# Layer one's tile 47 is taken up ahead of the last whole unit of statistics; ScalarE fetches 28 and 24 rows a tile in layers three and four

**Profiler page.** The page is one execution under the profiler, slowest core; times in us unless marked ns, Lnnn a source line. Parts: engine busy times, 40 slices in busy tenths (PEclk is TensorE's granted clock), DMA queues, the critical chain, the costliest instruction groups (busy, mean ns, idle before and its releaser), DMA issues.

```text
span 3830.1 us, 66912 instructions
## 1 busy us (share of the span) xinstructions
PE 2985.6 (78%) x12911; PEld 2238.1 (58%) x12911; DVE 1367.9 (36%) x3894; ACT 887.4 (23%) x2117; POOL 2876.9 (75%) x3052
## 2 busy tenths in 40 slices
PE   3667676666787777787788888989998878788787
PEld 2455565555565555555566666666666656566565
DVE  7787777767211211111122222222221222222221
ACT  4665555555100000000011111111111111111111
POOL 7777777777777777777777777777777777777775
PEclk7888888888878888888899999999998998999999
DMA  8444334444444444444444444444443444444443
GB/s 205 115 115 116 115 116 115 115 115 116 131 118 118 117 117 117 116 118 118 117 123 130 130 129 130 130 130 130 133 127 115 117 116 116 116 115 117 115 115 93
DMA packets 223352, 465.04 MB, mean 121 GB/s; under 512 B 70907, under 2 KB 119026, under 8 KB 222944
## 3 DMA queue, kind: packets, MB, share of 16 engines
q0 software_dynamic: 145728, 398.13, 36.3%
q10 hardware_dynamic: 50234, 44.73, 3.9%
q1 hardware_dynamic: 26982, 17.85, 1.9%
HBM read 428.44 MB, written 32.00 MB: 120 GB/s over the span
## 4 chain that ended last, share of the span: by engine, by line
POOL 72%; issue 23%; PE 2%; ACTq 1%; DVE 0%; DMA 0%; ACT 0%; POOLq 0%; DVEq 0%
POOL both L714 72%; PE ps L1439 1%; ACTq L856 1%; PE pB L474 1%; ACTq L891 0%; ACTq L851 0%; DMA both<-msg_dram,idx 0%; PE pB L475 0%; DVE ust L1123 0%; PE pB L507 0%; DMA idx_first<-in_src_dram 0%; PE ps L1406 0%; PE pA L467 0%; ACT tT L530 0%; ACT both L561 0%
## 5 line engine op out<-in xcount | busy, mean ns | idle before, releaser
L1439 PE MATMUL ps<-both,onehot 128*125 x7200 | 2017.8, 423 | 455.3 <-DMA both<-h_dram,idx 233.1
L1439 PEld LDWEIGHTS ps<-both,onehot 128*125 128x125 f32 x7200 | 1385.8, 206 | 923.4 <-issue 735.3
L714 POOL DMA_INDIRECT both<-h_dram,idx x1453 | 1373.7, 945 | 443.1 <-issue 442.5
L714 POOL DMA_INDIRECT both<-in_x_dram,idx x757 | 717.1, 947 | 230.8 <-issue 230.8
L714 POOL DMA_INDIRECT both<-msg_dram,idx x731 | 692.8, 948 | 223.0 <-issue 222.7
L1105 DVE SCALAR_TENSOR_TENSOR onehot<-dstf,bound,pI 128x2250 f32<-128x2250 f32 x200 | 511.6, 2558 | 41.8 <-issue 41.8
L530 ACT COPY tT<-pA 128x500 f32<-128x500 f32 (+1 forms) x200 | 104.0, 520 | 1479.0 <-PE pA L467 1199.4
L828 ACT ACTIVATE both<-both,usc 128x256 f32<-128x256 f32 x782 | 401.9, 588 | 28.7 <-DVE usc L1144 28.3
L585 DVE TENSOR_SCALAR aggn<-ps,rdeg 125x256 f32<-125x256 f32 x150 | 72.6, 484 | 808.5 <-PE ps L1439 806.8
L1123 DVE BATCH_NORM_STATS2 ust<-both 128x6 f32<-128x256 f32 x782 | 280.0, 412 | 148.4 <-DMA both<-in_x_dram,idx 98.9
L467 PE MATMUL pA<-ident,aggn 125*128 125x125 f32 x400 | 93.7, 323 | 273.6 <-DVE aggn L585 272.8
(11 more groups left out here) (172 smaller groups left out, 2103.4 us busy)
## 6 DMA issues: line engine op xcount, KB each, us to landing
both<-h_dram SPq DMA_DIRECT2D x4352, 1.0 KB
both<-h_dram ACTq DMA_DIRECT2D x2432, 1.0 KB
both<-in_x_dram SPq DMA_DIRECT2D x2176, 1.0 KB
both<-msg_dram SPq DMA_DIRECT2D x2176, 1.0 KB
both<-h_dram,idx POOLq DMA_INDIRECT x1453, 3.1
both<-in_x_dram,idx POOLq DMA_INDIRECT x757, 3.0
both<-msg_dram,idx POOLq DMA_INDIRECT x731, 3.7
h_dram<-Hs ACTq DMA_DIRECT2D x100, 112.0 KB
```

The source lines that it names most:

```text
L714: g.indirect_dma_start(ring[:, at:at + D], None, table, bass.IndirectOffsetOnAxis(idx[:, c:c + 1], 0))\
L1439: i = pe.matmul(ps[q][0:TN, 0:n], onehot[:, q, j, :], both[:, bass.ds(offs[j], n)], start=(j == 0 and (L == 0 or t >= HEADS)), stop=(j == ...
```

**Starting point.**

| | us |
|---|---|
| median of 3 runs | 3834.51 (3830.80 to 3835.28) |
| profiled execution, its own time | 3832.05 |
| its span in the profile | 3830.1 |
| TensorE matmuls busy | 2985.6 (78%) |
| VectorE busy | 1367.9 (36%) |
| ScalarE busy | 887.4 (23%) |
| GpSimd busy | 2876.9 (75%) |
| chain that ended last | GpSimd 72%, "issue" 23%, TensorE 2% |

**Computes.**

```python
h = relu(layernorm(x)); h[0] = mask_embed
for i in range(3):
    agg = segment_sum(h[src], dst) / deg
    z = bn_i(agg @ Wl[i] + b[i] + h @ Wr[i])
    h = (relu(z) if i != 2 else z) + h
x = x + h
f = relu(layernorm(x))                       # layer four
msg = two_layer_relu(f[src], W_rel[rel], b_rel[rel])
agg = segment_sum(msg, dst)
i, _, g, o = split(agg @ W_ih.T + b_ih + b_hh)
hn = sigmoid(o) * tanh(sigmoid(i) * tanh(g))
out = x + mlp3(hn)                           # two relu layers and W3, b3
```

**Patch.** ScalarE's row fetches are counted in rows instead of blocks of eight: 32 rows a tile in layer two as before, 28 in layer three (12, 8 and 8 at its three places) and 24 in layer four (12, 4 and 8), which gives layer three 9 chunks instead of 8 and layer four 8 instead of 5; GpSimd leaves these chunks out. In layer one, the unit of chunks 768 to 771 moves from tile 46's place to behind the scaling of tile 47's sum, on VectorE and on ScalarE. In layer four the first four gate activations wait for a semaphore of their own, the bias product of the last MLP layer comes ahead of its weight product, and behind the last tile seven products into a part of `pA` that nobody reads are put ahead of two MLP stages.

```diff
--- before.py
+++ after.py
@@ -44,22 +44,22 @@
 ROWS_EVERY, ROWS_FROM = 44, 70
 ROW_CHUNKS = list(range(ROWS_FROM, CHUNKS, ROWS_EVERY))
 NRC = len(ROW_CHUNKS)
-OWN_BLOCKS = {1: (1, 3), 2: (2, 1), 3: (1, 1)}
+OWN_ROWS = {1: (8, 24), 2: (12, 8, 8), 3: (12, 4, 8)}
 OWN_SLOTS = {1: 4, 2: 2, 3: 2}
 OWN_SEMS = 4
-BLOCK = 8
+LOAD = 16
 
 
 def own_last(L, m):
-    return ((m + 1) * P // BLOCK - 1) // sum(OWN_BLOCKS[L])
+    return ((m + 1) * P - 1) // sum(OWN_ROWS[L])
 
 
 def own_begin(L, m):
-    return m * P // BLOCK // sum(OWN_BLOCKS[L])
+    return m * P // sum(OWN_ROWS[L])
 
 
 def own_chunks(L):
-    every = ceil(P / BLOCK / sum(OWN_BLOCKS[L]) * PER_TILE)
+    every = ceil(P / sum(OWN_ROWS[L]) * PER_TILE)
     for c0 in range(every, CHUNKS):
         cs = list(range(c0, CHUNKS - J - 12, every))
         if all(s_high(own_last(L, m) + 2) + J <= c and c not in ROW_CHUNKS for m, c in enumerate(cs)):
@@ -89,6 +89,7 @@
 LT0, LSTEP = 14, 2
 NFIRST = 8
 LAST_UNITS = TILES - 5
+EARLY_UNITS = 3
 RELS = 8192.0
 
 
@@ -155,6 +156,10 @@
     return max(u + 1 for u, (_, cs) in enumerate(UNITS) if min(cs) <= c)
 
 
+def units_at(t):
+    return units_of(t + 2)[:EARLY_UNITS] if t == TILES - 4 else units_of(t + 2)
+
+
 def units_of(t):
     first, last = (units_to(min(s_high(i) + J - 1, CHUNKS - 1)) if i >= 0 else 0 for i in (t - 1, t))
     return range(first, last)
@@ -164,8 +169,8 @@
     return max(t for t in range(TILES) if s_low(t) <= c)
 
 
-OWN_EVERY = {i: own_chunks(i)[0] for i in OWN_BLOCKS}
-OWN_CHUNKS = {i: own_chunks(i)[1] for i in OWN_BLOCKS}
+OWN_EVERY = {i: own_chunks(i)[0] for i in OWN_ROWS}
+OWN_CHUNKS = {i: own_chunks(i)[1] for i in OWN_ROWS}
 
 
 def by_rows(L):
@@ -386,6 +391,7 @@
         s_tr = sem("s_tr")
         s_trc = sem("s_trc")
         s_z = sem("s_z")
+        s_zin = sem("s_zin")
         s_add = sem("s_add")
         s_new = sem("s_new")
         s_xt = [sem(f"s_xt{q}") for q in range(2)]
@@ -506,6 +512,8 @@
                 for m in range(2):
                     i = pe.matmul(o, wih[:, m, g * P:(g + 1) * P], tT[:, q, m, :],
                                   start=(m == 0), stop=(m == 1))
+                if c == 3:
+                    i.then_inc(s_zin, 1)
             i.then_inc(s_z, 1)
 
         def pe_w1(pe, t):
@@ -519,9 +527,9 @@
             pe.matmul(pD[:, P:P + TN], w2[:, :], z12[:, 0, :], start=True, stop=True).then_inc(s_w2, 1)
 
         def pe_w3(pe, t):
+            pe.matmul(pE[0:TN, 0:D], ones[0:1, 0:TN], b3r[0:1, :], start=True, stop=False)
             pe.wait_ge(s_w2c, t + 1)
-            pe.matmul(pE[0:TN, 0:D], z12[:, 1, :], w3[:, :], start=True, stop=False)
-            pe.matmul(pE[0:TN, 0:D], ones[0:1, 0:TN], b3r[0:1, :], start=False, stop=True).then_inc(s_w3, 1)
+            pe.matmul(pE[0:TN, 0:D], z12[:, 1, :], w3[:, :], start=False, stop=True).then_inc(s_w3, 1)
 
 
         def act_turned(a, L, k, q):
@@ -554,10 +562,12 @@
                 .then_inc(s_y2c, 1)
 
         def act_gates(a, k, t):
-            a.wait_ge(s_z, k + 1)
+            a.wait_ge(s_zin, t + 1)
             for c, (g, f) in enumerate(((0, ACT.Sigmoid), (1, ACT.Sigmoid), (4, ACT.Tanh),
                                         (5, ACT.Tanh), (6, ACT.Sigmoid), (7, ACT.Sigmoid))):
                 p = pB[:, c * TN:(c + 1) * TN] if c < 4 else pC[:, (c - 4) * TN:(c - 3) * TN]
+                if c == 4:
+                    a.wait_ge(s_z, k + 1)
                 i = a.activation(gate[:, c, :], p, f, bias=bihc[:, 0, g:g + 1])
             i.then_inc(s_gatec, 1)
             a.wait_ge(s_cell, t + 1)
@@ -837,37 +847,29 @@
                         unit_root(u + 1)
                     unit_rows(u)
 
-            def own_rows(L, t, u0, u1):
+            def own_rows(L, t, place):
+                if L not in OWN_CHUNKS:
+                    return
                 nodes, table = (N, (x, H[1], H[2])[L]) if L < LAYERS else (2 * N, MSG)
                 flat = table.rearrange("(a n) d -> a (n d)", a=1).bitcast(U8)
-                for u in range(u0, u1):
-                    at = (t * sum(OWN_BLOCKS[L]) + u) * BLOCK
+                at = t * sum(OWN_ROWS[L]) + sum(OWN_ROWS[L][:place])
+                end = min(at + OWN_ROWS[L][place], P * len(OWN_CHUNKS[L]))
+                if t == 0 and place == 0:
+                    all_stored(a, L)
+                while at < end:
                     m, p0 = at // P, at % P
-                    if m >= len(OWN_CHUNKS[L]):
-                        return
+                    n = min(end - at, P - p0, LOAD)
+                    at += n
                     at0 = own_at[L][m % OWN_SLOTS[L]]
                     if p0 == 0 and m >= OWN_SLOTS[L]:
                         a.wait_ge(s_agg, L * TILES + last_reader(OWN_CHUNKS[L][m - OWN_SLOTS[L]]) + 1)
                     _, rows = nc.values_load_multi_w_load_instructions(
-                        sidx_own[L][m:m + 1, L // LAYERS, p0:p0 + BLOCK], engines=(mybir.EngineType.Activation,),
+                        sidx_own[L][m:m + 1, L // LAYERS, p0:p0 + n], engines=(mybir.EngineType.Activation,),
                         min_val=0, max_val=(nodes - 1) * 4 * D,
                         skip_runtime_bounds_check_because="the indices of the edges' sources")
-                    for e in range(BLOCK):
+                    for e in range(n):
                         a.dma_start(scr[p0 + e:p0 + e + 1, at0:at0 + D].bitcast(U8),
                                     flat[:, bass.ds(rows[e], 4 * D)]).then_inc(s_own[m % OWN_SEMS], 16)
-
-            def rows_in_wait(L, t):
-                if L in OWN_CHUNKS:
-                    if t == 0:
-                        all_stored(a, L)
-                    own_rows(L, t, 0, 1)
-
-            def rows_behind(L, t):
-                if L in OWN_CHUNKS:
-                    own_rows(L, t, OWN_BLOCKS[L][0], sum(OWN_BLOCKS[L]))
-
-            def rows_between(L, t):
-                own_rows(L, t, 1, OWN_BLOCKS[L][0])
 
             general = flag_of(a)
             a.wait_ge(s_sidx, 5)
@@ -894,7 +896,9 @@
                                 a.dma_start(xt[0:TN, u, :], x[u * TN:(u + 1) * TN, :]).then_inc(s_xt[u], 16)
                         ready(a, s_z, k - 1)
                         act_turned(a, L, k, q)
-                        rows_in_wait(L, t)
+                        own_rows(L, t, 0)
+                        if L == 0 and t == TILES - 3:
+                            units(units_of(t + 1)[EARLY_UNITS:])
                         if L == 0 and t + 1 < STEPS:
                             norm_rows(t + 1)
                         if L == 0 and late_group(t - 2 * LSTEP) == len(LGROUPS) - 1:
@@ -906,16 +910,16 @@
                             a.wait_ge(s_new, k + 1)
                             store_rows(a, H[1], Hs[:, t * D:(t + 1) * D], t, stored(t))
                         if L == 0 and t + 2 < TILES:
-                            units(units_of(t + 2))
+                            units(units_at(t))
                         if L == LAYERS - 1:
                             ready(a, s_trh, t)
                             act_norm(a, t, q, hs(t))
                             ready(a, s_y1, t)
                             act_turned_h(a, t)
-                            rows_between(L, t)
+                            own_rows(L, t, 1)
                             ready(a, s_y2, t)
                             act_y1(a, t)
-                            rows_behind(L, t)
+                            own_rows(L, t, 2)
                             if t + 2 < TILES:
                                 a.wait_ge(s_add, t + 1)
                                 a.dma_start(xt[0:TN, t % 2, :], x[(t + 2) * TN:(t + 3) * TN, :])\
@@ -1453,6 +1460,9 @@
                         if L == LAYERS - 1 and t == 0:
                             pe.wait_ge(s_late, N_LATE)
                     for j, stage in stages(L, TILES - 1).items():
+                        if L == LAYERS:
+                            for _ in range({9: 6, 11: 1}.get(j, 0)):
+                                pe.matmul(pA[:, 256:512], ident[:, :], wih[:, 0, 0:D], start=True, stop=True)
                         stage()
             with pe.If(general > 0):
                 pe.sem_inc(g_sum, 1)
```

**Forecast.** GpSimd's stream of gathers was taken to bound the kernel; 5.0 (gathers) + 3.5 (end of layer one) + 2.0 (last tile) = 10.5 us off 3834.5 gave 3824 us, 8 times in 10 between 3818 and 3831.

**After the run.** The edit hardly moved the run time (-0.29%).

The changed kernel took 3821.40 us (median of 10 runs, 3820.34 to 3825.94) against 3833.22 us of the kernel before (10 runs): ratio 0.9971, 95% interval 0.9963 to 0.9979, so about 11 us less (8 to 14). The profiled execution took 3820.77 us and shows a span of 3818.0 us, 12.1 us less than before.

A forecast was written before the change was run, and what follows sets the result against it.

The forecast's parts named there:

- the gathers: GpSimd's stream in layers three and four: one and three chunks handed to ScalarE, 4 gathers less at 1.25 us, 5.0 us.
- the end of layer one: GpSimd's 4.13 us wait for tile 47's rows nearly vanishes with the unit behind tile 47's sum; 3.5 us counted.
- the last tile: Last tile: bias product (1.21 us) leaves the path, weight product (1.19 us) takes about half its time; 2 us counted.
- ScalarE's extra rows: Fetches cost ScalarE 1.4 us more a tile in layer three, 2.8 us in layer four; TensorE's waits absorb most.
- the wait for their rows: End of layer one: statistics of chunks 768 to 771, ahead of tile 47's scaling, wait for their rows until 953.73.
- The strongest way to the other side: Layer four: extra rows land on TensorE in full, 119 us against 91 us, ending near 3852 us; slower: chance 0.06.
- TensorE's reserve of 91 us: TensorE in layer four: 91.2 us of waits for gathers, expected to absorb most of ScalarE's added fetch time.
- the earlier gates: Last tile: earlier gates give little, since the added products fill that wait; no separate size given.
- The term that was counted: Last tile: bias product (1.21 us) off the path and weight product (1.19 us) at about half its time; 2 us.

**Why the prediction was right, and which of its terms were mis-sized.**

The forecast was 3824 us, 10.5 us less; the kernel took 3821.40 us, 11 us less by the ratio of 0.9971. Of the 2.6 us between the two times, 1.3 come from the kernel before, which took 3834.5 us in its first three runs and 3833.22 in all ten. That the sum came so near is in part luck: the gathers were counted 0.9 us too high, the end of layer one 0.5 us and the last tile 0.9 to 1.5 us too low. **The main cause: GpSimd's nearly unbroken stream of gathers, at 1.25 us a chunk, sets the kernel's time, and the change took about 8 us out of it (4.0 us of standstill at the end of layer one, 4.1 us by four gathers fewer) and shortened the serial work behind its last gather by 2.9 us.** Each piece was undone alone: with the statistics of chunks 768 to 771 put back ahead of tile 47's sum the kernel was 4.2 us slower than with the whole change, with ScalarE's extra rows taken back 2.7 us by the run times and 4.4 us by the trace, with the three alterations of layer four's stages (early gates, bias product in front, added products) taken back 4.2 us. The three times add up to 11.1 us, the whole gain; but each is the difference of two ratios with an interval of about 4.6 us to either side, so the pieces rest on the traces and not on this sum.

- **The end of layer one: the mechanism held, 3.5 us counted, 4.0 measured.** VectorE had held the finished sum of tile 47 until the statistics of chunks 768 to 771 were done. Only 0.71 us of that was the wait for their rows that the forecast named; the rest was VectorE's own work on them. With the sum in front, its scaling started at 952.89 us instead of 957.14 and GpSimd's standstill fell from 4.13 to 0.40 us. Nothing later took it up: layer three started 3.77 us sooner, and with the unit put back the standstill was 5.00 us and the last tile ended 5.87 us later.
- **The gathers: 5.0 us counted, 4.1 measured.** Layer three gave its 1.2 us; layer four gave 2.9 us for three gathers instead of 3.75. In these two executions a gather of layer four took about 1 ns longer on average (690.7 / 728 against 692.8 / 731 us), which makes 0.7 us over the layer and is all of the gap but 0.1 or 0.2 us. Whether the extra row fetches cause that nanosecond is open; it is no larger than what gathers differ by between executions (948 to 952 ns).
- **ScalarE's extra rows: absorbed, as forecast, but with little left.** The strongest way to the other side was that eight more rows a tile, 43 tiles of 2.77 us = 119 us, outrun TensorE's reserve of 91 us. That sum was low, as three chunks more are 384 rows, 133 us at the same 0.35 us a row. The cost came in full: TensorE's waits for ScalarE's copies and for what hangs on its gates rose from 13.7 + 25.0 to 72.3 + 99.9 us in layer four, 133 us more. Of this, 114 us were paid out of the 91.2 us of waits for gathered rows, now 6.8, and of a second reserve that the forecast had left out, the 39.5 us of waits for VectorE's scaling that frees a sum, now 10.0. The other 19 us are time in which TensorE was busy before: from 2852 to 3720 us it is busy for 671 us instead of 690; why the same work took less was not followed. GpSimd's stream did not feel it: its waits for TensorE over the whole kernel are 2.8 us in nine, none above 0.4 us, where its gap ahead of any gather is 0.30 us; with the extra rows taken back they are 3.2 us in nine.
- **The last tile: the step that failed, 2.0 us counted, 3.5 measured up to the final addition.** The forecast put the earlier gates at little, since the added products would fill the time that they win. That was wrong: the first gate starts 3.13 us behind the last tile's first transpose instead of 4.02, the MLP 6.36 us behind it instead of 7.22, so 0.9 us are won on the path. The products take none of it: the MLP starts 3.23 us behind the first gate with them and 3.21 us without. The term that was counted, the bias product off the path and a shorter weight product, came to its 2.0 us, though the weight product fell to 0.70 us and not to half of 1.19: from the MLP's start to the final addition are 3.02 us instead of 5.04. But it does not come without the early gates. From the first transpose to the final addition are 12.26 us in the kernel before, 12.76 with all three alterations taken back, 12.12 with the bias product in front alone, 10.57 with early gates alone and 9.38 with both, with or without the products: with the gates late the bias product takes 1.21 us and outlasts the activation that should hide it. What kept the weight product short in the changed kernel, the added products or the early gates, stays open: TensorE's clock held at its higher level up to the final addition in the three executions with the products and fell on the way in all five without, but with both other alterations in place it fell only 0.25 us ahead of that addition, too late to cost anything.
- **Ahead of that stretch, the other 0.6 us of the 3.5.** They lie between the last gather and the last tile's first transpose (5.74 to 5.15 us). They are not ascribed to the change: three kernels with all three alterations have 5.15 to 5.17 us there, three with late gates 5.71 to 5.74, two with early gates and no products 6.53 and 6.95, and why they fall into these groups was not followed.
- **The last store, 0.8 us.** From the final addition to the end of the span are 4.00 us, 4.76 before. The six kernels of the experiments have 3.6 to 4.0 us there, and the one with all three alterations of the stages taken back has 3.6, so no part of it is ascribed to the change.

The Trainium skill, "DMA: Bandwidth & Descriptors", section "Issuing engines are not separate DMA queues", says that transfers of all engines run on the same 16 DMA engines, and that starting them from several engines saves only the starting engine's time. The traces agree: the share of time that the 16 DMA engines are busy in layer four is 0.40 before and 0.41 after, and what was saved is GpSimd's 1.25 us a gather, for which ScalarE's queue pays 0.35 us for each of 128 rows.

**What to carry to other kernels.**

Where one engine's stream of issues runs through the whole kernel, price a change by where that stream stands still and by how many issues it has, and read the result from the start of its first issue in each stage: this parts a gain of 0.3% into its pieces, which run times alone could not do here. Before work is moved to another engine, add up all the waits of the engine that depends on it, not only those for the data concerned; and in a serial tail, start the next engine on the first half of a result: that brought 0.9 us here. Leave one thing out at a time before a filler is credited, and look at the clock before it is dismissed: without the added products the last tile took the same 9.38 us, but the clock fell 0.25 us ahead of its final addition.

**What the runs showed of the hardware that was not expected.**

- The last tile's weight product takes either 0.70 or about 1.2 us, by whether TensorE's granted clock has fallen to its lower level ahead of it. Without added products the fall came in each of five kernels: 6.1, 6.1 and 8.3 us behind the tile's first transpose with late gates, where TensorE stands 3.30 us ahead of the MLP, and 9.1 us behind it in both kernels with early gates, where it stands 2.41 us. Two of the falls came 2.1 and 2.2 us into a stand. After the same stand of 3.30 us the MLP's first product took 0.68 us in the kernel before and 1.18 and 1.19 us in the other two. Each is one execution of one kernel.
- GpSimd's gap between two gathers is 0.30 us in every stage and every kernel here, with or without more transfers on ScalarE's queue, and a layer with the same gathers differed by up to 3 us between executions: layer four with 24 rows a tile took 947.3 to 949.9 us from its first gather to the last, with a mean gather of 948 to 952 ns.
